# A post-norm layer with a delta-rule scan: the copy for the exponents in a PSUM bank, GpSimd without a wait for them, y's transposes ahead of the residual

## The chip, the cores and the metric

The kernel runs on one core of a Trainium2 chip. The metric is device time in microseconds (us) of one execution, as the median of several runs. TensorE is the matmul engine (PE in the profile; PEld are its weight loads), VectorE is DVE, ScalarE is ACT, GpSimd is POOL, SyncE is SP and here only issues DMAs.

## The reference

One layer over x of shape (16, 512, 128), fp32: linear attention by a delta rule with 16 heads of 8, a gated MLP, and an fp8-quantised linear layer, with a layer norm behind each of the two residual sums.

```
# attention block (x0 = hidden states)
xn = rmsnorm(x0, ln1)
q, k = l2norm(silu(xn @ Wq)), l2norm(silu(xn @ Wk))      # per head, dk = 8
v, beta = silu(xn @ Wv), sigmoid(xn @ Wb)
for each token t:                                        # state Sm: 8 x 8 per head and batch row
    Sm = Sm + beta_t * k_t (v_t - Sm k_t)^T ;  o_t = Sm q_t
h = x0 + o @ Wo
y = rmsnorm(h, ln2)
h = h + (silu(y @ Wg) * (y @ Wu)) @ Wd                   # 128 -> 512 -> 128
x1 = layernorm(x0 + h)
# fp8 block
xq = clip(x1 / input_scale, -448, 448).astype(float8_e4m3fn) * input_scale
out = layernorm(x1 + xq @ (w8 * weight_scale)^T + bias)
```

## The kernel before

The 512 tokens of each of the 16 batch rows are cut into 16 segments of 32 tokens; a segment is one tile of 16 x 32 = 512 tokens, which lies as 128 x (4 x 128) by tokens or, transposed, as 128 x 512 by features. The scan over the tokens is sequential: segment s follows s-1.

`body(s, ...)` of each engine is one iteration, in program order; the engines meet by semaphores alone, all placed by hand. An iteration holds work of many segments: the scan of s on VectorE, the projections of s+2 and the transposes of s+3 ahead of it, the attention's output of s-1, the gated MLP of s-2, the first layer norm and the copies for the quantisation of s-3, the quantised linear layer of s-4, the last norm of s-5. In the texts "segment s" is the iteration s, as VectorE's scan has it. `first_segments` fills this pipeline; `last_segments(a, b, c, d)` with segments 12 to 15 empties it, written out by hand.

VectorE's `body` has 56 slots, 7 for each of 8 chunks of 4 tokens (products L1486, sum L1491, outer products L1493, four state updates L1502). Other work is put into slots: the eleven steps of one reciprocal square root for all norms of the iteration in `NORM_SLOTS` 1 to 14, the products of gate and up for the third and fourth block of the MLP in slots 36 and 39 (`gated`, L1462), the exponents for the quantisation in slot 45 (`exponents`, L1403).

GpSimd's `body(s)` computes, in this order: the second half of the read-out of s-1 (products of states and q, `read_out`, L304), the rest of the quantisation of s-4 (L1236, L1239, L1242), the rows for the scan of s+1 (L324 and on, from VectorE's norm), the MLP's first two blocks (L1248, from ScalarE's `pool_gate` and `pool_up`), the clip (L1231), the solve of s+1 (L356, L359, three pairs), and the first half of the read-out of s. TensorE sums the read-out's products over eight planes (`sum_read_out`, L525).

The fp8 rounding is done in fp32: `scale_xs` on ScalarE makes two copies of x1, `xs` scaled by 1/input_scale, and `xs_round` scaled by 2^20 more (L908, L910). `exponents` on VectorE masks the exponent bits of `xs_round` into `magic`, GpSimd limits `magic`, adds it to xs and subtracts it again, and so rounds to the fp8 grid.

There are eight PSUM banks. `ps_g[0]` holds in turn the projection of q, xq's transposes (`ps_q`), and the gate of MLP blocks 0 and 2; `ps_g[1]` the projection of v, y's transposes and the up of blocks 0 and 2; `ps_x` and `ps_p` gate and up of blocks 1 and 3, `ps_x` also the transposes of xn. `ps_h` collects the residual x (`add_residual_h`, L665), then the attention's output.

SyncE issues all loads, stores and exchanges through DRAM in order; the stores of the last segment are shared with ScalarE (`store_rows` with ranges of four rows). In `last_segments`, `add_bias_apart` (L1269) makes w1b, which TensorE adds by `add_w1b_apart` ahead of the linear layer.

Of the kernel before, what the change touches and what calls it, by code (L numbers as in the profile page):

```python
# [53 lines left out]
def build(nc, x, Wq, Wk, Wv, Wb, Wo, ln1, ln2, Wg, Wu, Wd, W8, bias, iscale, wscale, out):  # L54
# [35 lines left out]
    with ctx:  # L90
# [279 lines left out]
        def _(sp):  # L370
# [118 lines left out]
            sp.wait_ge(last_yout_ok, 2)  # L489
            store_rows(sp, NSEG - 1, xh, range(R // 2), last_stored)  # L490
            sp.wait_ge(y_stored[0], NSEG // 2 * (16 * R))
# [5 lines left out]
        def _(pe):  # L497
# [153 lines left out]
            def project(n, i):  # L651

                w = (wk, wq, wv, wb)[i]
                if i == 0:
                    pe.wait_ge(xT_ok, n + 1)
                elif i < 3:
                    wait(pe, silu_ok, done(n - 4) * FC)
                    wait(pe, act_ok, done(n - 4) * VC)
                else:
                    pe.wait_ge(qkv_ok, n * 5 + 1)  # L660
                mm(projection_banks[i][0:w.shape[1], :], w[:], xT[:], start=True, stop=True).then_inc(proj_ok, 1)  # L661
# [87 lines left out]
            def body(s, par, pair_of, has):  # L749
# [12 lines left out]
                if has(-4):  # L762
                    wait(pe, qkv_ok, done(s + 3) * 5 - 3)
                    transpose_xq(s - 4, done(s - 2))
                if has(-1):
                    add_residual_h(s - 1, done(s - 4))
                if has(-2):
                    wait(pe, qkv_ok, done(s + 3) * 5 - 2)
                    transpose_y(s - 2)
                if has(-2):  # L770
                    for c in range(FC):
                        gate_up(s - 2, c, done(s - 3))
# [64 lines left out]
        def _(sc):  # L837
# [67 lines left out]
            def scale_xs(n):  # L905
# [3 lines left out]
                           scale=isc_inv[:, 0:1]).then_inc(xs_ok, 1)  # L909
                activation(xs_round[:], w1[n % 2][:].rearrange("p j d -> p (j d)"), ACT.Copy,  # L910
                           scale=isc_round[:, 0:1]).then_inc(xr_ok, 1)
# [88 lines left out]
            def last_yout_half(n):  # L1000
# [8 lines left out]
                sc.wait_ge(last_yout_ok, 2)  # L1009
                store_rows(sc, n, xh, range(R // 2, R), last_stored)  # L1010

# [96 lines left out]
            def body(s, par, pair_of, has):  # L1108
# [37 lines left out]
                if has(-2):  # L1146
                    silu_gate(s - 2, 2)
                if has(3):
                    scale_xn(s + 3, norm_end[s])
# [18 lines left out]
            def last_segments(a, b, c, d):  # L1168
# [11 lines left out]
                silu_gate(c, 2)  # L1180
                scale_xs(b)
                silu_gate(c, 3)
                last_h(d)
# [5 lines left out]
                last_w(c, "z14", z[c % 2])  # L1189
                scale_xs(c)  # L1190
                last_silu(d, 2)
                last_yout(a - 1, "r11", r[(a - 1) % 2])
# [18 lines left out]
        def _(pool):  # L1211
# [59 lines left out]
            def body(s, par, pair_of, has):  # L1271
# [20 lines left out]
                if has(0):  # L1292
                    if s < LAST:
                        wait(pool, exp_ok, s - 2)
                    read_out(s, par, 0)

            def last_segments(a, b, c, d):
# [6 lines left out]
                gated(c, 0)  # L1304
                gated(c, 1)
                clip(b)
                quantise(b)
                add_bias_apart(b)
                clip(c)
                quantise(c)  # L1310
                add_bias_apart(c)

# [7 lines left out]
        def _(dve):  # L1320
# [77 lines left out]

            def exponents(n):

                dve.wait_ge(xr_ok, n + 1)
                wait(dve, quant_ok, n * QUANT_OPS)
                V.tensor_scalar(magic[:].bitcast(I32), xs_round[:].bitcast(I32), EXPONENT_BITS, HALF_MORE,  # L1403
                                ALU.bitwise_and, ALU.bitwise_or).then_inc(exp_ok, 1)
# [135 lines left out]
            def last_segments(a, b, c, d):  # L1540
# [8 lines left out]
                gated(c, 3)  # L1549
                exponents(b)  # L1550
                moments("r12", r[a % 2], r_ok, a + 1)
                whole_norm("h15", ((ssh_ok, d + 1),), ((y_ok, d),))
                add_z(c)
# [4 lines left out]
                last_norm("r11", "r12")  # L1558
                exponents(c)
                last_gated(d, 2)  # L1560
# [99 lines left out]
```

## Time and profile before

| | |
|---|---|
| median of 3 runs | 600.09 us (595.47, 600.09, 600.88) |
| profiled execution, its own time | 600.45 us |
| its span, first to last instruction | 598.7 us |
| mean granted TensorE clock | 0.936 |
| VectorE busy | 531.2 us |
| TensorE busy, weight loads | 488.6 us, 307.8 us |
| GpSimd busy | 458.6 us |
| ScalarE busy | 411.9 us |

All times of rows are microseconds from the start of the span, for one execution. A segment takes 30 to 33 us: the scan of segment 0 begins at 37 us, that of segment 15 at 512, and the part after the scan at 545. A bracket at a row's end says how long its engine sat idle before it and what released it; rows of one engine may overlap, since an instruction begins while the one before it drains.

### The profile page before, as it was taken

How to read it: one execution, taken by the hardware profiler on the slowest of the kernel's cores; microseconds unless marked ns; L12 is line 12 of the kernel's file. 1: busy time of each engine (PE TensorE's matmuls, PEld its weight loads, DVE VectorE, ACT ScalarE, POOL GpSimd, SP SyncE). 2: the span in 40 equal slices, each digit the busy share in tenths (PEclk: the TensorE clock that was granted, in tenths of full speed). 3: DMA queues.
4: the chain of work that ended last, by engine and by line, in shares of the span. 5: the costliest groups of instructions: out<-in, count | busy, mean ns of one | idle time of the engine just before them, and what ended most of it. 6: DMA issues, size and time to landing. Idle time of an engine off the chain costs nothing.

```text
span 598.7 us, 9044 instructions
## 1 busy us (share of the span) xinstructions
PE 488.6 (82%) x2153; PEld 307.8 (51%) x2153; DVE 531.2 (89%) x1421; ACT 411.9 (69%) x1282; POOL 458.6 (77%) x334
## 2 busy tenths in 40 slices
PE   3654457979799989898989899898989788789881
PEld 1211334555555655564646465656555565648551
DVE  2589999999998999999999999999999999977666
ACT  4662343758669788888887878889696838274474
POOL 1008787896989998999899998999899989756430
PEclk9766677989999999999999999999999989799997
DMA  5856063543608071726364645536170803030112
GB/s 136 167 116 139 0 95 95 81 110 58 132 18 166 24 139 52 129 79 100 107 95 115 94 113 83 125 61 131 35 146 27 156 17 72 1 71 19 18 35 54
DMA packets 205716, 51.07 MB, mean 85 GB/s; under 512 B 163168, under 2 KB 205408, under 8 KB 205664
## 3 DMA queue, kind: packets, MB, share of 16 engines
q1 hardware_dynamic: 205088, 50.24, 41.3%
q8 instruction: 18, 0.29, 0.2%
q14 instruction: 34, 0.28, 0.2%
q10 hardware_dynamic: 576, 0.26, 0.2%
HBM read 27.93 MB, written 22.54 MB: 84 GB/s over the span
## 4 chain that ended last, share of the span: by engine, by line
DVE 41%; PE 31%; POOL 12%; issue 8%; ACT 6%; DMA 0%; ACTq 0%; DVEq 0%; POOLq 0%
PE ps_p L525 12%; DVE states L1502 11%; DVE outer_bank L1493 7%; DVE ws_prod L1486 7%; POOL qs_prod L304 6%; DVE scan_bank L1491 6%; PE ps_z L665 3%; POOL solve_tmp L356 2%; POOL wu_rows L359 2%; DVE act L1462 2%; PE ps_g L541 2%; PE ps_x L661 2%; PE ps_h L665 2%; PE ps_p L542 2%; PE ps_g L542 2%
## 5 line engine op out<-in xcount | busy, mean ns | idle before, releaser
L1502 DVE TENSOR_TENSOR states<-states,outer_bank 128x128 f32<-128x128 f32 x512 | 145.4, 284 | 11.6
L525 PE MATMUL ps_p<-qs_prod,ident 128*128 128x256 f32 x496 | 126.7, 413 | 34.2 <-POOL qs_prod L304 33.0
L304 POOL TENSOR_TENSOR qs_prod<-states,qn_rows 128x2048 f32<-128x2048 f32 (+1 forms) x32 | 142.9, 4486 | 3.6 <-DVE magic L1403 2.2
L525 PEld LDWEIGHTS ps_p<-qs_prod,ident 128*128 128x128 f32 x496 | 101.9, 209 | 68.2 <-POOL qs_prod L304 44.4
L1491 DVE TENSOR_REDUCE scan_bank<-ws_prod 128x64 f32<-128x576 f32 x128 | 97.2, 760 | 3.3
L1486 DVE TENSOR_TENSOR ws_prod<-scan_bank,states 128x512 f32<-128x512 f32 x128 | 88.4, 690 | 5.0
L1493 DVE TENSOR_TENSOR outer_bank<-scan_bank,kb_rows 128x512 f32<-128x512 f32 x128 | 89.1, 696 | 2.8
L359 POOL TENSOR_TENSOR wu_rows<-wu_rows,solve_tmp 128x768 f32<-128x768 f32 (+2 forms) x45 | 58.0, 1290 | 3.5
L1248 POOL TENSOR_TENSOR act<-pool_gate,pool_up 128x512 f32<-128x512 f32 x30 | 38.1, 1276 | 23.3 <-ACT pool_up L865 19.6
L696 PE MATMUL ps_z<-wd,act 128*128 128x128 f32 x448 | 53.1, 277 | 1.0 <-DVE act L1462 1.0
L356 POOL TENSOR_TENSOR solve_tmp<-pair,wu_rows 128x768 f32<-128x768 f32 (+2 forms) x45 | 48.3, 1072 | 5.5 <-DVE pair L1511 3.1
L696 PEld LDWEIGHTS ps_z<-wd,act 128*128 128x128 f32 x448 | 51.2, 192 | 1.6 <-DVE act L1462 1.5
L324 POOL TENSOR_TENSOR qn_rows<-raw,rs 128x512 f32<-128x512 f32 x16 | 23.2, 1449 | 34.4 <-DVE ws_prod L1630 34.4
L324 POOL TENSOR_TENSOR wu_rows<-raw,rs 128x512 f32<-128x512 f32 x15 | 21.8, 1450 | 27.4 <-DVE rs L1368 15.0
L1042 ACT ACTIVATE betaT<-ps_x 16x512 f32<-16x512 f32 x16 | 9.4, 586 | 47.0 <-PE ps_x L661 47.0
L502 PE MATMUL ps_x<-ident,xn 128*128 128x128 f32 x64 | 12.4, 326 | 34.4 <-ACT xn L847 20.3
L541 PE MATMUL ps_g<-yT,wg 128*128 128x512 f32 x60 | 32.2, 618 | 9.6 <-ACT yT L898 9.6
L1162 ACT ACTIVATE ws_prod<-wu_rows 128x512 f32<-128x512 f32 x15 | 17.2, 1146 | 22.3 <-POOL wu_rows L359 22.2
L343 POOL TENSOR_TENSOR pair_prod<-wu_rows,kb_rows 128x384 f32<-128x384 f32 (+2 forms) x45 | 31.3, 723 | 1.2
L856 ACT ACTIVATE o_lane<-ps_p 128x256 f32<-128x256 f32 x32 | 19.4, 607 | 16.5 <-PE ps_p L525 14.5
L541 PE MATMUL ps_x<-yT,wg 128*128 128x512 f32 x60 | 30.6, 592 | 0.0
L542 PE MATMUL ps_g<-yT,wu 128*128 128x512 f32 x60 | 30.6, 592 | 0.0
(221 smaller groups left out, 1141.6 us busy)
## 6 DMA issues: line engine op xcount, KB each, us to landing
d_qkv<-qkvT SPq DMA_DIRECT2D x48, 256.0 KB, 4.4
raw<-d_qkv SPq DMA_DIRECT2D x32, 384.0 KB, 3.8
xr<-in_L_attn_hidden_states SPq DMA_DIRECT2D x64, 64.0 KB, 2.0
d_o<-o_lane SPq DMA_DIRECT2D x16, 256.0 KB, 2.2
oT<-d_o SPq DMA_DIRECT2D x16, 256.0 KB, 3.1
xa<-in_L_attn_hidden_states SPq DMA_DIRECT2D x62, 64.0 KB, 2.3
out<-yout SPq DMA_DIRECT2D x60, 64.0 KB, 2.0
d_stat<-ssT SPq DMA_DIRECT2D x32, 32.0 KB, 2.1
```

The costliest lines, as they stand in the source:

```text
L304: return tensor_tensor(qs_prod[half][:, :, cols].rearrange("p k (t s v) -> p t s v k", s=SL, v=DK), states[:, t0:t0 + count].rearrange("p ...
L324: return tt(dst[:, :, :, 0:DK], raw[:, which].rearrange("p s d t -> p t s d"), per_token(r), ALU.mult)
L356: tt(tmp, coef.unsqueeze(4).broadcast_to(shape), wc[:, :, j:j + 1].broadcast_to(shape), ALU.mult).then_inc(solve_ok, 1)
L359: tt(wc[:, :, j + 1:C], wc[:, :, j + 1:C], tmp, ALU.subtract).then_inc(solve_ok, 1)
L525: last = mm(ps_o, ident[:], qs_prod[half][:, k, :], start=(k == 0), stop=(k == DK - 1))
L541: mm(to_gate[:], wg[:, c * P:(c + 1) * P], yT[:], start=True, stop=True)
L542: mm(to_up[:], wu[:, c * P:(c + 1) * P], yT[:], start=True, stop=True).then_inc(gu_ok, 1)
L696: last = mm(ps_z[:, j * P:(j + 1) * P], act[:, c, j * P:(j + 1) * P], wd[:, c, :], start=False, stop=(j == J - 1 and c == FC - 1))
L1486: V.tensor_tensor(ws_prod[par][:, t0:t0 + C, :, :, 0:DK], w_chunks[:, c % 2 * C:c % 2 * C + C].unsqueeze(3).broadcast_to([P, C, SL, DK, DK ...
L1491: V.tensor_reduce(nu, ws_prod[par][:, t0:t0 + C], AX_X, ALU.add).then_inc(scan_ok, 1)
L1493: V.tensor_tensor(outer.rearrange("p c (s v k) -> p c s v k", s=SL, v=DK), nu.unsqueeze(4).broadcast_to([P, C, SL, DK, DK]), kb_rows[par][ ...
L1502: V.tensor_tensor(states[:, t0 + i, :], states[:, (t0 + i - 1) % T, :], outer[:, i, :], ALU.subtract).then_inc(scan_ok, 1)
```

## The change

- `scale_round` takes the second copy out of `scale_xs`. In `body` it stands behind the SiLU of the third gate (`silu_gate(s - 2, 2)`), waits for it, and writes into its PSUM bank `ps_g[0]`. `exponents` reads it there. The projections of q and v, which write `ps_g`, wait for the exponents of n - 5. In `last_segments` the copy still goes to `xs_round` in SBUF.
- GpSimd's wait for the exponents ahead of the first half of the read-out is gone.
- On TensorE, y's transposes stand ahead of the residual x (`add_residual_h`).
- In the part after the scan: `add_bias_apart` ahead of the clip for two segments on GpSimd; the norm h15 ahead of the moments r12 on VectorE; of the last segment's stores SyncE issues one and ScalarE three, not two and two.

```
@@ sync, last segments
-            store_rows(sp, NSEG - 1, xh, range(R // 2), last_stored)
+            store_rows(sp, NSEG - 1, xh, range(1), last_stored)
@@ tensor, project
                 elif i < 3:
+                    wait(pe, exp_ok, n - 5)
                     wait(pe, silu_ok, done(n - 4) * FC)
                     wait(pe, act_ok, done(n - 4) * VC)
@@ tensor, body
                     transpose_xq(s - 4, done(s - 2))
-                if has(-1):
-                    add_residual_h(s - 1, done(s - 4))
                 if has(-2):
                     wait(pe, qkv_ok, done(s + 3) * 5 - 2)
                     transpose_y(s - 2)
+                if has(-1):
+                    add_residual_h(s - 1, done(s - 4))
@@ scalar, scale_xs
                 activation(xs[:], w1[n % 2][:].rearrange("p j d -> p (j d)"), ACT.Copy,
                            scale=isc_inv[:, 0:1]).then_inc(xs_ok, 1)
-                activation(xs_round[:], w1[n % 2][:].rearrange("p j d -> p (j d)"), ACT.Copy,
+
+            def scale_round(n, dst):
+                activation(dst[:], w1[n % 2][:].rearrange("p j d -> p (j d)"), ACT.Copy,
                            scale=isc_round[:, 0:1]).then_inc(xr_ok, 1)
@@ scalar, last store, body, last segments
-                store_rows(sc, n, xh, range(R // 2, R), last_stored)
+                store_rows(sc, n, xh, range(1, R), last_stored)
                 if has(-2):
                     silu_gate(s - 2, 2)
+                if has(-3):
+                    sc.wait_ge(silu_ok, (s - 2) * FC + 3)
+                    scale_round(s - 3, ps_g[0])
                 scale_xs(b)
+                scale_round(b, xs_round)
                 scale_xs(c)
+                scale_round(c, xs_round)
@@ gpsimd, body, last_segments
                 if has(0):
-                    if s < LAST:
-                        wait(pool, exp_ok, s - 2)
                     read_out(s, par, 0)
                 gated(c, 1)
+                add_bias_apart(b)
                 clip(b)
                 quantise(b)
-                add_bias_apart(b)
+                add_bias_apart(c)
                 clip(c)
                 quantise(c)
-                add_bias_apart(c)
@@ vector
-            def exponents(n):
+            def exponents(n, rounded=ps_g[0]):
-                V.tensor_scalar(magic[:].bitcast(I32), xs_round[:].bitcast(I32), EXPONENT_BITS, HALF_MORE,
+                V.tensor_scalar(magic[:].bitcast(I32), rounded[:].bitcast(I32), EXPONENT_BITS, HALF_MORE,
-                exponents(b)
+                exponents(b, xs_round)
+                whole_norm("h15", ((ssh_ok, d + 1),), ((y_ok, d),))
                 moments("r12", r[a % 2], r_ok, a + 1)
-                whole_norm("h15", ((ssh_ok, d + 1),), ((y_ok, d),))
-                exponents(c)
+                exponents(c, xs_round)
```

ScalarE in the middle of a steady iteration, from xs to the fourth gate (gate<-ps_g is the SiLU of the third block, gate<-ps_x of the fourth), before and then now:

```order
L908 ACTIVATE xs<-w_1,isc_inv 128x512
L910 ACTIVATE xs_round<-w_1,isc_round 128x512
L847 ACTIVATE yout<-r,nmean_rs,rs 128x128 x4
L868 ACTIVATE gate<-ps_g 128x512
L847 ACTIVATE xn<-xa,rs 128x128 x4
L868 ACTIVATE gate<-ps_x 128x512
```

```order
L909 ACTIVATE xs<-w_1,isc_inv 128x512
L848 ACTIVATE yout<-r,nmean_rs,rs 128x128 x4
L869 ACTIVATE gate<-ps_g 128x512
L913 ACTIVATE ps_g<-w_1,isc_round 128x512
L848 ACTIVATE xn<-xa,rs 128x128 x4
L869 ACTIVATE gate<-ps_x 128x512
```

The second copy moved from ahead of yout and the third gate to between the third gate and xn.

TensorE in a steady iteration, from the second half of the sums to the first gate, before and then now:

```order
L525 MATMUL ps_p<-qs_prod,ident 128x256 x8
L502 MATMUL ps_g<-identh,xq 128x128 x4
L665 MATMUL ps_h<-xr,ident 128x512
L502 MATMUL ps_g<-ident,y 128x128 x4
L541 MATMUL ps_g<-yT,wg 128x512
```

```order
L525 MATMUL ps_p<-qs_prod,ident 128x256 x8
L502 MATMUL ps_g<-identh,xq 128x128 x4
L502 MATMUL ps_g<-ident,y 128x128 x4
L666 MATMUL ps_h<-xr,ident 128x512
L541 MATMUL ps_g<-yT,wg 128x512
```

The residual moved behind y's transposes, next to the first gate's matmul.

GpSimd behind its last products with the gates, where w1b is the copy with the bias, before and then now:

```order
L1248 TENSOR_TENSOR act<-pool_gate,pool_up 128x512 x2
L1231 TENSOR_SCALAR xs<-xs 128x512
L1236 TENSOR_SCALAR magic<-magic 128x512
L1239 TENSOR_TENSOR xs<-xs,magic 128x512
L1242 TENSOR_TENSOR xq<-xs,magic 128x512
L1269 TENSOR_TENSOR w1b<-w_1,bias_b 128x512
```

```order
L1256 TENSOR_TENSOR act<-pool_gate,pool_up 128x512 x2
L1277 TENSOR_TENSOR w1b<-w_1,bias_b 128x512
L1239 TENSOR_SCALAR xs<-xs 128x512
L1244 TENSOR_SCALAR magic<-magic 128x512
L1247 TENSOR_TENSOR xs<-xs,magic 128x512
L1250 TENSOR_TENSOR xq<-xs,magic 128x512
```

The addition of the bias moved from behind the quantisation of its segment to ahead of it.

## Rows read from the trace of the kernel before

**Rows 1.** The page, busy us, share of the span and instructions of each engine.

```profile
PE 488.6 (82%) x2153; PEld 307.8 (51%) x2153; DVE 531.2 (89%) x1421; ACT 411.9 (69%) x1282; POOL 458.6 (77%) x334
```

**Rows 2.** The page, granted TensorE clock in tenths, span in 40 slices.

```profile
PEclk9766677989999999999999999999999989799997
```

**Rows 3.** Timeline of VectorE: start us, us, engine, line, operation, count, [idle <-releaser].

```profile
182.40 0.69 DVE L1462 TENSOR_TENSOR act<-gate,ps_g 128x512 f32<-128x512 f32 x1 [1.00 <-ACT gate L868]
...
278.57 0.69 DVE L1462 TENSOR_TENSOR act<-gate,ps_g 128x512 f32<-128x512 f32 x1 [0.25 <-ACT gate L868]
...
284.19 0.90 DVE L1403 TENSOR_SCALAR magic<-xs_round 128x512 int32<-128x512 int32 x1
285.01 0.92 DVE L1502 TENSOR_TENSOR states<-states,outer_bank 128x128 f32<-128x128 f32 x3
...
291.98 0.30 DVE L1389 TENSOR_SCALAR rs<-scan_bank 128x144 int32<-128x144 int32 x1
...
310.32 0.68 DVE L1462 TENSOR_TENSOR act<-gate,ps_g 128x512 f32<-128x512 f32 x1
...
312.23 0.68 DVE L1462 TENSOR_TENSOR act<-gate,ps_p 128x512 f32<-128x512 f32 x1
...
315.93 0.42 DVE L1403 TENSOR_SCALAR magic<-xs_round 128x512 int32<-128x512 int32 x1
```

**Rows 4.** Timeline of GpSimd, segments 5, 7 and 14.

```profile
221.80 9.08 POOL L304 TENSOR_TENSOR qs_prod<-states,qn_rows 128x2048 f32<-128x2048 f32 x2 [0.36 <-DVE magic L1403]
...
284.08 0.73 POOL L359 TENSOR_TENSOR wu_rows<-wu_rows,solve_tmp 128x256 f32<-128x256 f32 x1
...
507.45 9.03 POOL L304 TENSOR_TENSOR qs_prod<-states,qn_rows 128x2048 f32<-128x2048 f32 x2 [0.36 <-DVE magic L1403]
```

**Rows 5.** Waits: engine line <- releaser: us in total, times, longest.

```profile
DVE act L1462 <- ACT gate L868: 9.0, 11, 2.8
```

**Rows 6.** Timeline of ScalarE, segment 8 and the part after the scan.

```profile
298.90 1.26 ACT L847 ACTIVATE y<-h,rs 128x128 f32<-128x128 f32 x4
...
307.45 0.72 ACT L910 ACTIVATE xs_round<-w,isc_round 128x512 f32<-128x512 f32 x1
308.06 1.64 ACT L847 ACTIVATE yout<-r,nmean_rs,rs 128x128 f32<-128x128 f32 x4
309.60 0.58 ACT L868 ACTIVATE gate<-ps_g 128x512 f32<-128x512 f32 x1
...
311.24 0.59 ACT L868 ACTIVATE gate<-ps_x 128x512 f32<-128x512 f32 x1
...
562.94 1.28 ACT L847 ACTIVATE y<-h,rs 128x128 f32<-128x128 f32 x4 [2.23 <-DVE rs L1368]
```

**Rows 7.** Timeline of TensorE, segments 8 and 9.

```profile
299.93 1.08 PE L665 MATMUL ps_h<-xr,ident 128*128 128x512 f32 x2
300.84 0.60 PE L502 MATMUL ps_g<-ident,y 128*128 128x128 f32 x4
302.13 1.13 PE L541 MATMUL ps_g<-yT,wg 128*128 128x512 f32 x2 [0.69 <-ACT yT L898]
...
321.50 3.72 PE L525 MATMUL ps_p<-qs_prod,ident 128*128 128x256 f32 x16 [0.27 <-POOL qs_prod L304]
...
343.69 0.63 PE L502 MATMUL ps_x<-ident,xn 128*128 128x128 f32 x4 [1.82 <-ACT gate L868]
```

**Rows 8.** Timeline of TensorE, segment 3.

```profile
129.25 5.29 PE L525 MATMUL ps_p<-qs_prod,ident 128*128 128x256 f32 x16 [2.48 <-POOL qs_prod L304]
```

**Rows 9.** Timeline of GpSimd, the part after the scan.

```profile
563.18 1.26 POOL L1269 TENSOR_TENSOR w1b<-w,bias_b 128x512 f32<-128x512 f32 x1
```

**Rows 10.** Timeline of TensorE, the part after the scan.

```profile
564.50 1.13 PE L665 MATMUL ps_h<-w1b,ident 128*128 128x512 f32 x2 [1.10 <-POOL w1b L1269]
```

**Rows 11.** Timeline of the end: DMAs that ScalarE and SyncE issue.

```profile
594.91 0.90 ACTq L290 DMA_DIRECT2D out<-xh  x2
595.96 0.93 SPq L290 DMA_DIRECT2D out<-xh  x2
```

## The prediction

> **What bounds the kernel now.** I read the page's busy shares first [rows 1]: VectorE is busy 89% of the span, TensorE 82%, GpSimd 77%. No engine idles much, so what counts is which one waits in the steady segments. VectorE's timeline of two neighbouring segments [rows 3] shows the two sorts that alternate from segment 6 to 13. In segment 7 the exponents' instruction starts at 284.19 and the next instruction at 285.01, 0.82 us later; in segment 8 the exponents start at 315.93, take 0.42 us, and the products with the gates (310.32 and 312.23) show no wait. From exponents to exponents that is 31.74 us, of which VectorE waits for nothing: it sets the pace. GpSimd's timeline [rows 4] shows where the 0.82 comes from: its last subtraction of the solve runs from 284.08 to 284.81, the VectorE instruction beside it takes 0.90 instead of 0.42 us, and GpSimd's read-out behind it then starts 0.36 us late, as the brackets at 221.80 and 507.45 have it, both released by the exponents. The read-out of one segment feeds TensorE's sums, these ScalarE's gates, and these VectorE's products at slots 36 and 39 of the next segment; a late read-out thus comes back as a wait of VectorE a segment later. The list of waits has 9.0 us of these in 11 places, the longest 2.8 in segment 15 [rows 5]. In a steady segment it is 0.25 (278.57), in segment 4 it is 1.00 (182.40) [rows 3]; segments 3 to 5 hold about 2.5 of the 9.0.
>
> TensorE is close behind. Its sums start 0.27 us after the engine is free (321.50 [rows 7]), so a TensorE that loses 0.27 us or GpSimd's 31 us round that gets longer would be the next bound.
>
> **The exponents from PSUM.** The instruction now reads 512 elements in PSUM. The nearest row is the seed step of the norm, the same operation on integers from PSUM to SBUF: 144 elements in 0.30 us. The product at 310.32, which also reads PSUM, takes 0.68 us for 512, so the 368 elements more cost 0.38, and the exponents should take 0.68. An instruction here overlaps the next by 0.08 (0.90 long, the next 0.82 behind) [rows 3], so it holds the engine for 0.60 us. The lower end is 0.33 us (no price for PSUM at all), the upper 0.82 (the stall stays). I take 0.60, which is the same form's row. A segment then takes 31.74 - 0.82 + 0.60 = 31.52 us, in every segment that has no wait. Segments 6 to 14 took from the read-out at 221.80 to that at 507.45, 285.65 us for nine [rows 4], or 31.74 each; now 283.7. **Gain: 1.9 us.** Half of it is the 0.25 us waits that stop; the faster sort of segment loses 0.27 us each time.
>
> The Trainium skill, VectorE: DVE Perf Modes, section Why PSUM operands drop a tier, says that an fp32 operation with a PSUM operand runs one element a cycle, and the trace agrees: 368 elements more take 0.38 us. The same page's section on the TRN2 errata prices a PSUM source 62 cycles above an SBUF source; by that alone, an estimate from the page, nine segments would gain 0.6 us less. The seed step's row reads PSUM itself and so holds whatever PSUM costs.
>
> **GpSimd without the wait.** The read-out follows the solve directly, 0.36 us earlier where it waited. In steady segments this is not a gain by itself: VectorE is the bound. It is what keeps the gates early.
>
> **The copy of xs moved on ScalarE.** Before, xs_round (307.45, the next at 308.06: 0.61 us) stood ahead of yout and the third gate's SiLU [rows 6]. It now stands behind that SiLU and waits for it, so the SiLU (309.60) comes 0.61 us earlier, and VectorE's product at slot 36 may start 0.61 us earlier. The fourth gate's SiLU (311.24, 1.64 us behind the third) now comes behind the copy as well: SiLU 0.58, a hand-over of 0.1 (0.06 from GpSimd to TensorE at 564.44 [rows 9, 10]), copy 0.6, and xn 1.17, which is the 1.64 less a SiLU's 0.47, together 2.45 us behind the third. With the third 0.61 earlier that is 0.2 us later than it was, less what TensorE gives (next part, 0.4). VectorE needs it at slot 39, 1.9 us behind slot 36: in a steady segment slot 36 itself has about 1 us to spare and the fourth gate 0.4; where slot 36 waits, slot 39 waits 0.5 us more. No row shows ScalarE writing to PSUM. I bound the copy by 0.5 us (PSUM to SBUF, the SiLU's 0.47 from start to start) and 0.72 (xs_round in full) and take 0.6, that of the same source.
>
> The Trainium skill, ScalarE: Activation LUTs, section Step-by-step, calls PSUM the faster target for ScalarE. By that the copy would take the lower end, the fourth gate would be 0.1 us earlier, and the sum the same; no run here shows it yet.
>
> **y's transposes ahead of x on TensorE.** Before: the residual matmuls (299.93, two passes, 0.91 us), y's transposes (300.84), then 0.69 us of waiting for yT [rows 7]. Now the residual lies in that wait. But the transposes can't start at 299.93: y is ready at 298.90 + 1.26 = 300.16 [rows 6]. From 300.2 on: transposes 0.6 to 300.85, residual 0.86 to 301.7, while ScalarE copies yT to 301.5. The gates start at about 301.75 instead of 302.13: **0.4 us earlier** on the way to GpSimd's products and ScalarE's gates. In steady segments it is cover, not gain. If it brought nothing, slot 36 would still have 0.5 us to spare.
>
> **Where waits stood: segments 3 to 5.** Here the round GpSimd, TensorE, ScalarE, GpSimd sets the pace, and TensorE's sums run at a lower granted clock (5.29 us at 129.25 instead of 3.72 at 321.50, behind 2.48 us of idle time [rows 2, 7, 8]; segment 4's are alike). The shorter exponents give 3 x 0.22 = 0.66 us. The third gate comes 0.9, 1.3 and 1.7 us earlier (0.61, and 0.3 to 0.4 in each round), against a VectorE that is also ahead by up to 1.1; with 0.3 to 0.5 us of new waiting at slot 39 in each, the 2.5 us of waits shrink by 0.45. **Gain: 1.1 us.** The next late thing there is the fourth gate.
>
> **Segment 15 and the turn to the tail.** VectorE's wait of 2.8 us shrinks by 1.0, but TensorE, which has hardly a gap there, must finish add, linear, sums and down ahead of y's transposes for segment 14. It follows ScalarE's copy of h, which comes behind the fourth gate: 0.2 to 0.4 earlier. **Gain: 0.4 us.**
>
> **The tail.** w1b of segment 13 is added before its clip and quantise instead of behind them. Before, TensorE had finished the down product at 563.40 and waited 1.10 us for w1b, 563.18 + 1.26 = 564.44 on GpSimd [rows 9, 10]. Now w1b is done some 6 us sooner, and the squares of h and add_r, the other things that this matmul waits for, are done by then as well. y's transposes behind it need y, ready at 562.94 + 1.28 = 564.22 [rows 6], just as TensorE gets to them (563.40 + 0.96); the moved norm h15 makes y 0.15 us earlier. From there TensorE is without a gap to the last down product, and the rest hangs on it. The clips behind the moved additions start 0.4 to 0.8 us later, which the wait for the exponents hides; uncovered, they would take 0.4 back. **Gain: 1.1 us.**
>
> **The last stores.** SyncE comes to its two at 595.96, after the stores of yout, and takes 0.93 us; ScalarE's two start at 594.91 and take 0.90 [rows 11]. With one and three, SyncE issues its last at 595.96 and not 596.43, ScalarE at about 595.8. **Gain: 0.46 us.**
>
> **Sum.** 1.9 + 1.1 + 0.4 + 1.1 + 0.5 = 5.0 us. The profiled execution took 600.45 us (span 598.7), 0.4 above the median of the three runs, 600.09; I take the gain off the median: 595.1 us, 0.8% less.
>
> **Rivals.**
> (a) The stall stays: the exponents still write to SBUF beside GpSimd, and that alone may cost the 0.82. Against it: the seed step at 291.98, PSUM to SBUF, runs while GpSimd works and takes its plain 0.30. Then segments stay at 31.74: 5.0 less 1.9 and 0.66 leaves 2.4 us, 597.7.
> (b) The hand-over on ScalarE is dear. The fourth gate, and with it the xn transposes (which waited for it, 343.69, 1.82 us [rows 7]), have 0.2 us gained against before, and TensorE some 0.3 to spare. Beyond 0.5 us above my estimate each 0.1 costs 0.1 in each of 12 segments; a copy 0.8 us dearer than I think gives 3.6 us back, 598.7.
> (c) The other side: TensorE's clock. It waits 1.82 us before the xn transposes now and by my sum 2.0 afterwards, since the gates end 0.4 us earlier and the release only 0.2. After 2.48 us of idle the sums ran at the lower clock, after 1.8 us they did not. If 2.0 is enough, a fall costs 5.3 - 3.72 = 1.6 us less the 0.3 of slack, 1.3 in each of 12 segments: 15.6 - 5.0 = 10.6 us more, 610.7. It decides somewhere between 1.8 and 2.5 us of idle.
> (d) More than forecast: one of the two falls of the clock at segments 3 and 4, or the long one at 15, goes as TensorE comes earlier. Each is worth 1.6 to 3 us: 592.5.
>
> **Chances.** Forecast 0.58, (a) 0.12, (b) 0.08, (c) 0.06, (d) 0.16. The range takes in (d), (a), (b) and the bounds of the costs: 590.5 to 602. About 1% (6 us) is what a measurement of this kernel tells from no change, as the three runs lie 5.4 us apart. The forecast lies just inside it, so faster by over 1%: 0.38, within 1%: 0.55, slower: 0.07.
>
> **What would show it.** In the profile after: exponents of 0.68 us in every segment, next instruction 0.6 behind; no wait of the read-out; segments of 31.5 us, all alike; the third gate's SiLU 1.0 us earlier against the read-out, the fourth 0.2; TensorE's wait for yT gone; no wait for w1b at the tail; SyncE with one last store. I am wrong if VectorE waits at slot 39 in steady segments, if the granted clock falls between 180 and 470 us, or if the copy takes over 1 us.

## The result and the profile after

The changed kernel took 592.16 us (median of 15 runs, 591.63 to 594.55); the kernel before took 597.74 in 15 runs (595.41 to 600.88). The ratio is 0.992, 95% interval 0.990 to 0.994: 0.8% faster, as forecast in size. The runs of the kernel before come in two sorts, near 596 and near 600 us (the profiled one, 600.45, is of the second), so its median hangs on how many of each there are: in the three later sets, of 17 to 23 runs, it is 596.25 to 596.52, and against those the changed kernel is 4.1 to 4.4 us faster, not 5.6. The profiled execution took 591.79 us, its span is 590.1 us against 598.7.

The page's busy line and granted clock, which answer to [rows 1, 2]:

```profile
PE 489.2 (83%) x2153; PEld 309.1 (52%) x2153; DVE 530.2 (90%) x1421; ACT 413.8 (70%) x1282; POOL 457.2 (77%) x334
...
PEclk9776577999799999998999999899999979899995
```

VectorE is still the busiest and has lost 1.0 us of work. In the clock's line two new slices of 8 stand in the steady part, where [rows 2] has 9 throughout.

VectorE's timeline in segments 7 and 8 (start us, us, engine, line, operation, count, [idle <-releaser]), against [rows 3], and below it the waits for the gates, against [rows 5]:

```profile
274.14 0.68 DVE L1468 TENSOR_TENSOR act<-gate,ps_g 128x512 f32<-128x512 f32 x1
...
279.74 0.68 DVE L1409 TENSOR_SCALAR magic<-ps_g 128x512 int32<-128x512 int32 x1
...
287.01 0.31 DVE L1387 TENSOR_SCALAR scan_bank<-sumsq 128x144 f32<-128x144 f32 x1 [0.41 <-ACT zz L848]
306.16 0.68 DVE L1468 TENSOR_TENSOR act<-gate,ps_g 128x512 f32<-128x512 f32 x1
308.07 0.68 DVE L1468 TENSOR_TENSOR act<-gate,ps_p 128x512 f32<-128x512 f32 x1
311.76 0.68 DVE L1409 TENSOR_SCALAR magic<-ps_g 128x512 int32<-128x512 int32 x1
```

```profile
DVE act L1468 <- ACT gate L869: 2.6, 3, 1.9
```

The exponents take 0.68 us from PSUM, neither product waits, and the waits for gates are 2.6 us instead of 9.0. But from exponents to exponents (279.74 to 311.76) it is 32.02 us, not 31.52: there is a new wait of 0.41 us for ScalarE's zz at 287.01. TensorE's timeline of segments 7 and 8 shows what is behind it, against [rows 7]:

```profile
264.14 0.63 PE L502 MATMUL ps_g<-ident,y 128*128 128x128 f32 x4 [0.18 <-issue]
264.60 1.02 PE L666 MATMUL ps_h<-xr,ident 128*128 128x512 f32 x2
265.46 1.11 PE L541 MATMUL ps_g<-yT,wg 128*128 128x512 f32 x2
...
275.44 0.63 PE L502 MATMUL ps_x<-ident,xn 128*128 128x128 f32 x4 [1.97 <-ACT gate L869]
275.91 1.64 PE L666 MATMUL ps_h<-w,ident 128*128 128x512 f32 x2
277.34 1.91 PE L748 MATMUL ps_h<-bias_b,ident 128*128 128x512 f32 x2
279.05 1.14 PE L688 MATMUL ps_h<-w8part,xqT 128*128 128x128 bf16 x12
...
307.91 0.63 PE L502 MATMUL ps_x<-ident,xn 128*128 128x128 f32 x4 [1.97 <-ACT gate L869]
```

The wait for yT is gone (265.46 has no bracket). The wait ahead of the xn transposes has grown from 1.82 to 1.97 us. Behind the one at 275.44 two fp32 matmuls take 1.64 and 1.91 us; the like instructions at 264.60 and 265.46 take 1.02 and 1.11. The stretches behind the two waits (window, length, busy time and count of each engine, granted clock, DMA share, GB/s):

```profile
276.00:279.60 3.60, 3.60 (x11) 1.51 (x11) 3.43 (x8) 1.62 (x9) 3.37 (x4) 0.54 0.14 22
307.90:311.50 3.60, 3.59 (x26) 2.54 (x27) 3.46 (x8) 2.55 (x14) 3.37 (x4) 1.00 0.22 36
```

The first ran at a granted clock of 0.54, so nearly all of it at the lower level, 1.2 GHz of 2.4; the second, behind an equally long wait, at 1.00. This happened in segments 7 and 10 (from 276 and 372 us on); the segments behind them take 32.01 and 31.79 us, the others 31.51 to 31.69. TensorE's results come late, and ScalarE, which reads them, with it:

```profile
272.31 0.58 ACT L869 ACTIVATE gate<-ps_g 128x512 f32<-128x512 f32 x1
272.93 0.69 ACT L913 ACTIVATE ps_g<-w,isc_round 128x512 f32<-128x512 f32 x1
273.55 1.26 ACT L848 ACTIVATE xn<-xa,rs 128x128 f32<-128x128 f32 x4
274.72 0.57 ACT L869 ACTIVATE gate<-ps_x 128x512 f32<-128x512 f32 x1
...
280.27 0.28 ACT L848 ACTIVATE r<-ps_h 128x128 f32<-128x128 f32 x1 [2.66 <-issue]
...
311.05 0.28 ACT L848 ACTIVATE r<-ps_h 128x128 f32<-128x128 f32 x1 [0.97 <-issue]
```

The copy into PSUM holds ScalarE 0.62 us (272.93 to 273.55); the fourth gate's SiLU comes 2.41 us behind the third (forecast 2.45). The reading of ps_h waits 2.66 us behind the slow matmuls and 0.97 in the next segment.

GpSimd's read-outs of segments 5 and 14, with no bracket now [rows 4], the last subtraction of a solve between them, and its w1b in the tail, against [rows 9]; then TensorE's sums in segment 15 and its w1b matmul [rows 10]; then the last stores [rows 11]:

```profile
217.50 9.09 POOL L304 TENSOR_TENSOR qs_prod<-states,qn_rows 128x2048 f32<-128x2048 f32 x2
...
279.82 0.73 POOL L359 TENSOR_TENSOR wu_rows<-wu_rows,solve_tmp 128x256 f32<-128x256 f32 x1
...
502.56 9.05 POOL L304 TENSOR_TENSOR qs_prod<-states,qn_rows 128x2048 f32<-128x2048 f32 x2
...
549.09 1.28 POOL L1277 TENSOR_TENSOR w1b<-w,bias_b 128x512 f32<-128x512 f32 x1
```

```profile
507.16 5.41 PE L525 MATMUL ps_p<-qs_prod,ident 128*128 128x256 f32 x16 [3.33 <-POOL qs_prod L304]
...
555.93 1.02 PE L666 MATMUL ps_h<-w1b,ident 128*128 128x512 f32 x2
```

```profile
586.39 1.40 ACTq L290 DMA_DIRECT2D out<-xh  x3
587.43 0.45 SPq L290 DMA_DIRECT2D out<-xh  x1
```

From read-out to read-out nine segments took 285.06 us, against 285.65: 0.6 less, where 1.9 was forecast. TensorE's wait for w1b is gone. The last issue is at 587.43, 2.6 us ahead of the span's end, as the one at 596.43 was 2.3 ahead of it.

Where the 8.6 us between the two spans lie, by the traces (a segment goes from the scan's first instruction to the next one's; the last three stretches meet at TensorE's first y transpose for segment 14 and at its matmul of w1b):

```
stretch                              before   after   less
start to scan                         37.24   36.70   0.54
segments 0 to 2                       90.97   90.90   0.07
segments 3 to 5                       98.20   94.50   3.70
segments 6 to 14                     285.65  284.68   0.97
segment 15, to y's transposes         33.13   31.17   1.96
from there to w1b's matmul            19.31   17.99   1.32
from there to the end                 34.23   34.13   0.10
```

### The profile page after: what moved, and what is told of

It is laid out like the page before. It is cut to its first block and busy times, and to the rows that moved or that the text cites. A ratio compares the mean times of both kernels' runs of the same rounds, so it can differ in the third digit from the quotient of the medians.

```text
span 590.1 us, 9032 instructions
## 1 busy us (share of the span) xinstructions
PE 489.2 (83%) x2153; PEld 309.1 (52%) x2153; DVE 530.2 (90%) x1421; ACT 413.8 (70%) x1282; POOL 457.2 (77%) x334
## 5 line engine op out<-in xcount | busy, mean ns | idle before, releaser
L525 PE MATMUL ps_p<-qs_prod,ident 128*128 128x256 f32 x496 | 122.4, 403 | 27.2 <-POOL qs_prod L304 26.0
L525 PEld LDWEIGHTS ps_p<-qs_prod,ident 128*128 128x128 f32 x496 | 99.4, 203 | 59.3 <-POOL qs_prod L304 35.3
L697 PE MATMUL ps_z<-wd,act 128*128 128x128 f32 x448 | 56.2, 286 | 4.5 <-DVE act L1468 4.5
L697 PEld LDWEIGHTS ps_z<-wd,act 128*128 128x128 f32 x448 | 54.4, 202 | 5.0 <-DVE act L1468 5.0
L542 PE MATMUL ps_p<-yT,wu 128*128 128x512 f32 x60 | 30.6, 592 | 0.0
```

What stands on the lines that cost most here:

```text
L525: last = mm(ps_o, ident[:], qs_prod[half][:, k, :], start=(k == 0), stop=(k == DK - 1))
L542: mm(to_up[:], wu[:, c * P:(c + 1) * P], yT[:], start=True, stop=True).then_inc(gu_ok, 1)
L697: last = mm(ps_z[:, j * P:(j + 1) * P], act[:, c, j * P:(j + 1) * P], wd[:, c, :], start=False, stop=(j == J - 1 and c == FC - 1))
```

## The experiments

Ten kernels ran. The time of each is a median with its range; the ratio is to the kernel before in runs on the same chip, over all of them, and is not the quotient of two medians. Differences between two of the ten kernels, or to the changed kernel, are often between sets of runs on different chips; the kernel before differs by up to 0.3 us between these sets.

**The copy alone.**

```
before, with: scale_round behind silu_gate(s - 2, 2) into ps_g[0],
exponents from ps_g[0], project's wait for exp_ok;
-                    if s < LAST:
-                        wait(pool, exp_ok, s - 2)
y's transposes, the tail and the last stores stay as before
```

> The kernel before with the copy in the PSUM bank, the exponents read from there and GpSimd's wait gone; y's transposes, the tail and the last stores as before. If VectorE's pace is what the copy changes (my account), exponents take 0.68 us in every segment, steady segments take 31.5 us and VectorE never waits at slot 36 there, since the third gate is still 0.6 us earlier; the gain is 2.5 to 4 us of the 5.6, so 594 to 595. Rival, all the gain comes from the tail and the lead-in: the time stays within 1 us of before, 597 to 598.5.

Measured: 598.61 us (595.86 to 601.79, 12 runs), ratio 1.002 (0.999 to 1.005). No gain at all, and the expectation failed. Its granted clock, TensorE in its segment 6, and VectorE behind it in segment 7:

```profile
PEclk9776687999899989899999999999989989799997
```

```profile
246.39 0.63 PE L502 MATMUL ps_x<-ident,xn 128*128 128x128 f32 x4 [1.97 <-ACT gate L869]
246.86 1.07 PE L666 MATMUL ps_h<-w,ident 128*128 128x512 f32 x2
247.77 1.87 PE L748 MATMUL ps_h<-bias_b,ident 128*128 128x512 f32 x2
249.43 1.49 PE L688 MATMUL ps_h<-w8part,xqT 128*128 128x128 bf16 x12
```

```profile
257.89 0.31 DVE L1387 TENSOR_SCALAR scan_bank<-sumsq 128x144 f32<-128x144 f32 x1 [1.05 <-ACT zz L848]
```

Its undisturbed segments take 31.53 us, as forecast. But a wait of 1.97 us stands ahead of a fall of the clock in four segments, and the segment behind each is 1.0 to 1.5 us longer: segments 6 to 14 take 32.73, 32.99, 31.53, 31.64, 32.69, 31.53, 31.54, 32.56 and 31.53 us.

**All but y's order.**

```
-                if has(-2):
-                    wait(pe, qkv_ok, done(s + 3) * 5 - 2)
-                    transpose_y(s - 2)
                 if has(-1):
                     add_residual_h(s - 1, done(s - 4))
+                if has(-2):
+                    wait(pe, qkv_ok, done(s + 3) * 5 - 2)
+                    transpose_y(s - 2)
```

> The changed kernel with y's transposes behind the residual again. If the order on TensorE is only cover, steady segments stay at 31.5 us, TensorE's idle time ahead of the xn transposes goes from 1.97 back to about 1.6 us, and the two falls of the clock at 276 and 372 us go with it; the time is within 1.5 us of the changed kernel, 591 to 594. If the order carries the gain, the third gate comes too late for slot 36 and the time goes back by 3 us or more, to 595 or above.

Measured: 598.17 us (594.86 to 600.85, 12 runs), ratio 1.001 (0.999 to 1.004). Failed again: I had called the order cover, and without it nothing is left of the changed kernel's gain; the two differ by 6.0 us. Four of its segments 6 to 14 take 32.7 to 32.8 us, three of them behind a fall of the clock in the segment before; the fourth, segment 14, holds the fall that every one of the kernels has between 470 and 481 us. TensorE's row behind such a fall and VectorE's wait, beside 0.41 us in the changed kernel:

```profile
246.92 1.91 PE L748 MATMUL ps_h<-bias_b,ident 128*128 128x512 f32 x2
```

```profile
256.70 0.31 DVE L1387 TENSOR_SCALAR scan_bank<-sumsq 128x144 f32<-128x144 f32 x1 [0.91 <-ACT zz L848]
```

With y's transposes ahead, the TensorE work is earlier against the scan, and the like fall costs 0.3 to 0.5 us.

**The copy at its new place, but in SBUF.**

```
-                    scale_round(s - 3, ps_g[0])
+                    scale_round(s - 3, xs_round)
-            def exponents(n, rounded=ps_g[0]):
+            def exponents(n, rounded=xs_round):
```

> The changed kernel, but in the steady segments too the copy goes to SBUF, at its new place, and the exponents read it there; GpSimd does not wait. If the 0.90 us came from GpSimd working beside it, some exponents take 0.42 us and others 0.8 to 1.0, or more where the read-out is running, and segments take 31.3 to 31.8 us; the time is 0 to 2 us above the changed kernel's. If PSUM brought nothing but a dearer read, all take 0.42 us, segments 31.26, and the time falls by 2 us or more, to 590.

Measured: 592.05 us (591.48 to 593.48, 6 runs), ratio 0.991 (0.988 to 0.994), the same as the changed kernel. The steady exponents went by the second of the two expectations, the time by the first. VectorE and ScalarE in its segment 7:

```profile
280.56 0.42 DVE L1409 TENSOR_SCALAR magic<-xs_round 128x512 int32<-128x512 int32 x1
```

```profile
274.14 0.72 ACT L913 ACTIVATE xs_round<-w,isc_round 128x512 f32<-128x512 f32 x1
```

The exponents from SBUF take 0.42 us, and undisturbed segments 31.27 instead of 31.52. So the PSUM bank is no remedy here but a price of 0.25 us a segment. Two falls remain (segments 32.32 and 32.30, 1.0 us each, since the quicker scan has less to spare), and they eat what SBUF gives.

**The copy later, behind xT.**

```
-                if has(-3):
-                    sc.wait_ge(silu_ok, (s - 2) * FC + 3)
-                    scale_round(s - 3, ps_g[0])
@@ behind copy_xT(s + 3)
+                if has(-3):
+                    sc.wait_ge(silu_ok, (s - 2) * FC + 3)
+                    scale_round(s - 3, ps_g[0])
```

> The changed kernel with the copy to PSUM not between the third and the fourth gate but behind the copy of xT, where ScalarE waits 1 to 2.7 us for the linear layer anyway. My account: the fourth gate and the xn transposes come 0.6 us earlier, TensorE's idle time ahead of them falls from 1.97 to about 1.4 us, the clock does not fall between 180 and 470 us, every steady segment takes 31.5 us, and the time is 0.5 to 1.5 us below the changed kernel, 590.7 to 591.7. Rival: the falls come from something else and stay, and the time is the same, or above it, since the copy holds up the mean of r.

Measured: 592.13 us (590.85 to 592.53, 6 runs), ratio 0.990 (0.988 to 0.993). The fourth gate follows the third by 1.65 us again, and TensorE:

```profile
306.05 0.63 PE L502 MATMUL ps_x<-ident,xn 128*128 128x128 f32 x4 [1.21 <-ACT gate L869]
```

The waiting is 1.21 us instead of 1.97 (expected 1.4), there is no fall between 180 and 470 us, and the segments 6 to 14 take 31.53 us, one of them 31.65. Nine segments take 283.92 us, against the 283.7 that I had forecast for the change itself. What falls away there (0.8) comes back in segment 15, 31.25 us to the scan's end instead of 30.51, so that the median is the same: the falls went as expected, the 0.5 to 1.5 us of gain did not come.

**y's order alone.**

```
before, with transpose_y(s - 2) ahead of add_residual_h(s - 1, ...)
```

> The kernel before with nothing but y's transposes ahead of the residual. The theory after the first four runs: TensorE's order carries the gain, since it takes the round read-out, sums, gates, products 0.4 us below VectorE's, and the wait at slot 36 in every second segment was 0.34. Then slot 36 never waits in steady segments, the exponents take 0.42 us from SBUF, steady segments take 31.3 us instead of 31.74, and the time falls by 3 to 5 us, to 592 to 594. The theory of the prediction (the order is cover, the copy carries the gain): 0 to 1 us, 596 to 597.5.

Measured: 590.27 us (589.55 to 591.07, 6 runs), ratio 0.989 (0.985 to 0.992): two moved calls beat the whole change by 1.9 us, and the 592 to 594 that I had expected. VectorE, GpSimd and TensorE in its segment 8, and its clock:

```profile
304.36 0.68 DVE L1462 TENSOR_TENSOR act<-gate,ps_g 128x512 f32<-128x512 f32 x1
...
309.97 0.42 DVE L1403 TENSOR_SCALAR magic<-xs_round 128x512 int32<-128x512 int32 x1
```

```profile
310.07 0.91 POOL L359 TENSOR_TENSOR wu_rows<-wu_rows,solve_tmp 128x256 f32<-128x256 f32 x1
310.94 9.08 POOL L304 TENSOR_TENSOR qs_prod<-states,qn_rows 128x2048 f32<-128x2048 f32 x2
```

```profile
296.10 1.11 PE L541 MATMUL ps_g<-yT,wg 128*128 128x512 f32 x2
...
305.94 0.63 PE L502 MATMUL ps_x<-ident,xn 128*128 128x128 f32 x4 [1.83 <-ACT gate L868]
```

```profile
PEclk9776577999799999999999999999999979899996
```

The gate is in time in every segment from 6 to 13, so the exponents start 26.16 us into the segment instead of 26.51 in every second one. There they begin ahead of GpSimd's last subtraction (309.97, 310.07): they take 0.42 us and the subtraction 0.91. In [rows 3, 4] the subtraction began first (284.08, 284.19), took 0.73 and the exponents 0.90. The 0.82 us stall was a consequence of the 0.25 us wait at slot 36, which put the exponents 0.35 us later, and I had it the other way round. Segment 14 of this kernel, the one in which slot 36 does wait (0.75 us, behind the fall at 470 us), has the long exponents again, and takes 32.59 us:

```profile
498.57 0.89 DVE L1403 TENSOR_SCALAR magic<-xs_round 128x512 int32<-128x512 int32 x1
```

The Trainium skill, SBUF — State Buffer, section SBUF: two separate sides, says that GpSimd and a VectorE instruction of a mode that uses two ports share a pair of ports, which the one that starts first keeps to its end while the other is blocked. The four rows agree as to who pays: the first one keeps its plain time, the later one is longer, the exponents by 0.48 us and the subtraction by 0.18.

**The tail alone.**

```
before, with add_bias_apart ahead of clip for both segments on GpSimd
and whole_norm("h15", ...) ahead of moments("r12", ...)
```

> The kernel before with the addition of the bias ahead of the clip on GpSimd and the norm h15 ahead of the moments, nothing else. From y's transposes of segment 14 to the end the profile is 1.1 to 1.3 us shorter than before; the time is 595 to 596.5. If another path is close behind w1b, 0.3 us or less.

Measured: 596.34 us (594.81 to 599.70, 12 runs), ratio 1.000 (0.997 to 1.002). Its profile has the gain (18.04 us from y's transposes to w1b's matmul instead of 19.31), but the median, though inside the 595 to 596.5 expected, is 0.1 us below that of the kernel before in the same set (596.43) and doesn't show it: the runs of this kernel, like those of the one before, spread over 5 us. Its segments 3 to 5, where nothing differs from before, took 94.60 us against 98.20 in the profile of before.

**The late copy with the old y order.**

```
the copy behind copy_xT(s + 3), still into ps_g[0], and
add_residual_h(s - 1, ...) ahead of transpose_y(s - 2)
```

> The changed kernel with the copy to PSUM behind the copy of xT, and y's transposes behind the residual again. It tells whether the falls of the clock took the gain of the first two kernels: they stood where the fourth gate was late and TensorE sat idle for 1.96 us ahead of the xn transposes. If so, this idle time is 1.4 us here, the clock does not fall between 180 and 470 us, all steady segments take 31.5 us and the time is 593 to 595, against 598.2 with the copy between the gates. If the round itself is too long without the order on TensorE, waits at slot 36 stay and the time is 597 or more.

Measured: 592.83 us (591.59 to 596.65, 8 runs), ratio 0.993 (0.990 to 0.996). Against all but y's order (598.17) only the copy's place differs, and it is worth 5.3 us: the wait ahead of the xn transposes is 1.21 instead of 1.96, no fall in the steady stretch, segments of 31.53, and a time just below the 593 to 595 expected. y's order is worth 6.0 us beside the early copy, 0.7 beside the late one (592.83 against 592.13), and 6.2 in the kernel before (596.43 against 590.27). And against the kernel before this kernel is 3.6 us faster, 1.3 of which is the tail: the third gate that comes earlier is a remedy for slot 36 as well, as long as the copy doesn't hold up the fourth. In the steady segments the two remedies do the same work, so their gains don't add up.

**Late, and in SBUF.**

```
the changed kernel, with the copy behind copy_xT(s + 3) into xs_round:
-                    wait(pe, exp_ok, n - 5)
+                    scale_round(s - 3, xs_round)
-            def exponents(n, rounded=ps_g[0]):
+            def exponents(n, rounded=xs_round):
```

> The changed kernel with the copy behind the copy of xT and to SBUF, the exponents reading SBUF, no wait for them on TensorE's projections or on GpSimd. If VectorE meets GpSimd's short instructions only, the exponents take 0.42 us, steady segments 31.27 us without a fall of the clock, 12 x 0.26 = 3.1 us less than with PSUM: 588.5 to 589.5, faster than both kernels. If the stall comes back without the late gate, exponents take 0.8 to 0.9 and segments 31.75: 594.

Measured: 589.03 us (588.19 to 589.74, 6 runs), ratio 0.986 (0.983 to 0.990): 3.1 us less than the changed kernel. Each of the two repairs by itself gave nothing. Together the segments 6 to 14 are 31.28 us (one 31.38), 281.59 for nine:

```profile
279.20 0.42 DVE L1407 TENSOR_SCALAR magic<-xs_round 128x512 int32<-128x512 int32 x1
...
310.48 0.42 DVE L1407 TENSOR_SCALAR magic<-xs_round 128x512 int32<-128x512 int32 x1
```

**The change without its tail**, since alone it had stayed unclear.

```
 clip(b); quantise(b); add_bias_apart(b); clip(c); quantise(c); add_bias_apart(c)
 moments("r12", ...); whole_norm("h15", ...)
```

> The change without its order in the part after the scan: w1b is added behind the quantisation again, and the norm h15 stands behind the moments r12 again. Theory A (the tail's 1.3 us of the profile is real time, and it was only hidden in the spread where it was tried alone): from the start of y's transposes for segment 14 to w1b's matmul 19.3 us as before, not 18.0, and a median 1.1 to 1.3 us above the changed kernel's 592.2, so about 593.4. Theory B (what is won there is lost behind it): the stretch is 19.3 but the time stays at 592.2.

Measured: 593.71 us (592.47 to 595.21, 12 runs), ratio 0.994 (0.991 to 0.996), 1.55 above the changed kernel by the medians and 0.8 by the means (593.6 and 592.8), so between theories A and B the times alone decide little. The profiles decide for the stretch: from y's transposes to w1b's matmul it is 19.27 to 19.33 us in the four kernels with the old order and 17.98 to 18.05 in the eight with the new one. TensorE's row with the old wait:

```profile
556.89 1.12 PE L666 MATMUL ps_h<-w1b,ident 128*128 128x512 f32 x2 [1.12 <-POOL w1b L1277]
```

**y's order with tail and stores.**

```
before, with transpose_y ahead of add_residual_h, the tail's order, and
the last stores as range(1) on SyncE and range(1, R) on ScalarE
```

> The kernel before with three parts of the change: y's transposes ahead of the residual, the order of the tail, the last stores one and three. The copy stays in SBUF ahead of the third gate, GpSimd's wait stays. Theory A (the parts add up): 590.3, which y's order alone gave, less 1.3 for the tail and 0.1 for the stores: 588.9. Theory B (the tail gives nothing in the whole, as when it was tried alone): 590.3. In both, segments of 31.27 us and no fall of the granted clock between segments 6 and 14.

Measured: 588.81 us (587.55 to 589.88, 6 runs), ratio 0.985 (0.981 to 0.988), 1.46 below y's order alone (1.6 by the means). That is the tail and the stores together, as theory A has it: the parts add up. With the late SBUF copy (589.03) it is the fastest version, and it needs no copy moved. The xn transposes:

```profile
306.48 0.63 PE L502 MATMUL ps_x<-ident,xn 128*128 128x128 f32 x4 [1.82 <-ACT gate L868]
```

## Why the prediction was right in size and wrong in its parts

**The total** of 5.0 us held: 592.16 against 597.74 is 5.6, and 4.1 to 4.4 against the later sets of the kernel before. The 595.1 itself was 2.9 too high, since 2.35 of that is the start, a median of three runs of 600.09 that fifteen runs put at 597.74 and the later sets at 596.25 to 596.52.

**"Exponents from PSUM", 1.9 us in segments 6 to 14.** Its quantities came out: 0.68 us for the instruction, 31.52 for a segment without a wait. The nine segments still gained only 0.97, because two of them stood behind a fall of the clock (0.5 and 0.3 us) and two had 0.1 and 0.2 of rest. And the reason was wrong: the stall was no property of the SBUF source. With the gate in time it vanishes from the steady segments and the same instruction takes 0.42, in four kernels (the early and the late SBUF copy, y's order alone and with the tail). By itself, with the copy between the gates, this part gave nothing.

**"GpSimd without the wait", no gain by itself.** The brackets are gone. y's order with the wait left in has the read-out right behind the solve too (310.07 + 0.91, 310.94), and no kernel here differs in this wait alone; no run shows a gain from it.

**"The copy moved on ScalarE."** Copy 0.62 from start to start (forecast 0.6), fourth gate 2.41 us behind the third (2.45); against the read-out of segment 5 the third gate comes 1.1 us earlier than before (1.0) and the fourth 0.4 (0.2); no wait at slot 39: right. What I gave too little weight is the price of the fourth gate's delay on TensorE, next.

**Rival (c), the clock.** I gave it 0.06, put the point between 1.8 and 2.5 us of idle, and counted on all segments or none. It is real, and it is the other half of this change. That the copy between the gates brings the falls is shown: with the copy later they are gone, with y's order (late copy) and without it. What length of wait it takes is only seen side by side. Wherever the wait ahead of the xn transposes was 1.96 or 1.97 us (the changed kernel, the copy alone, no y order, SBUF early, no tail), two to four falls stood between 180 and 470 us; wherever it was 1.84 or less (the kernel before, the late copies, y's order alone and with the tail, the tail alone), none did. But only 14 of the 37 waits of 1.96 or 1.97 had a fall behind them. What picks the segment stays open. My price, 1.3 us for a fall, was good without y's order (1.0 to 1.5) and too high in the changed kernel (0.3 and 0.5; without its tail 0.2 to 0.5; with the exponents from SBUF again 1.0). I had named a fall between 180 and 470 us as a sign of being wrong, and there were two.

**"In steady segments it is cover, not gain."** This failed most. In the kernel before, y's order alone takes away the wait at slot 36 and with it the stall: 2.8 us in segments 6 to 14 (282.86 instead of 285.65) and 2.2 to the scan's end in segment 15 (30.48 instead of 32.66). The term of 0.4 us was there (the third gate's SiLU ends 20.33 us into a segment instead of 20.86); I had given the 0.5 us to spare at slot 36 to the moved copy, which also brings it, and so counted y's order as the spare one. Of two remedies for one wait, the one with side effects got the credit. With it falls the first step of the prediction, that VectorE waits for nothing there and "sets the pace": it waited at slot 36 in five of the nine segments, and an order on TensorE, which takes no work off VectorE, shortened them.

**Segments 3 to 5, 1.1 us.** The profiles show 3.70, but the tail alone, identical to before in this part, shows 3.60. So nearly all of it is where the clock fell in the profiled run of before (the sums at 129.25 [rows 8]; in the changed kernel's run they took 3.72 us behind 1.08 of idle). The segments are now 31.47 to 31.52; those of the tail alone 31.23, 31.29 and 32.09. By these two profiles that part of the change is worth 0.1 here, not 1.1.

**Segment 15, 0.4 us.** Measured 1.96. The sums there took 5.41 us instead of 6.73, and VectorE's wait at slot 36 fell from 2.8 to 0.22:

```profile
526.61 0.69 DVE L1468 TENSOR_TENSOR act<-gate,ps_g 128x512 f32<-128x512 f32 x1 [0.22 <-ACT gate L869]
```

The copy alone has 32.42 us to the scan's end, y's order alone 30.48. But what one kernel loses in segment 15 another loses in segment 14, so the two are better taken together: 64.8 us before, 62.2 now, 64.0 with the copy alone, 63.1 with y's order alone. Of the 2.5 us less, y's order alone gives 1.7 and the copy alone 0.8.

**The tail, 1.1 us.** 1.32 by the profile, and 1.3 in three other pairs of kernels that differ in it; 1.55 as a difference of medians (0.8 of means), 1.46 together with the stores, nothing where it was tried alone. Right by the profiles, and the rows that priced it were the most direct ones, one wait with its releaser [rows 10].

**The last stores, 0.46 us.** Only 0.1 from xh to the end of the span. SyncE issues one store, as forecast, but its issue ended the execution no earlier: the last issue stands 2.6 us ahead of the end, where it stood 2.3. This part wasn't tried alone.

The account: forecast 1.9 + 1.1 + 0.4 + 1.1 + 0.5; found in the profiles 1.0 + 3.7 (0.1 of it the change's) + 2.0 + 1.3 + 0.1, and 0.5 in the start, which differs as much between kernels that are alike there (36.4 to 37.3 us). That is 8.6 us, the difference of two profiled runs; without the 3.6 in segments 3 to 5 and the 0.5 it is 4.5, near the 4.1 to 4.4 of the later sets. The sum was met by errors that cancel: 0.9 and 1.0 us too much in the steady segments and in segments 3 to 5, 1.6 too little in segment 15.

## What to carry to other kernels

- When an instruction is slow only in some rounds, look first at what shifted it: here 0.35 us of lateness put it behind the other engine's instruction and cost 0.5 us more, and the cheap repair was the lateness (two calls in another order), not a new place for the data.
- If two edits both remove a wait, price each alone before the first is credited. A delay added to an engine that has time must be followed to who waits for it: the copy between the gates made TensorE's wait 0.15 us longer, the clock fell behind some of these waits, and the copy gave nothing when it stood alone.
- Compare a stretch of two profiles with a third kernel whose code is the same there: 98.2 and 94.6 us here tell how much of a difference is the run's.

## What the runs showed of the hardware

- In the steady segments the granted clock of TensorE fell to its lower level behind 14 of 37 waits of 1.96 or 1.97 us (five kernels, all with the copy between the gates), and behind none of the shorter ones, up to 1.84 us (seven kernels).
- VectorE's exponents, an integer instruction on 128x512 words of 4 bytes, took 0.42 us from SBUF and 0.68 from PSUM, but 0.90 from SBUF when GpSimd's instruction had begun 0.11 us before it; GpSimd's took 0.91 instead of 0.73 when VectorE's had begun 0.10 us before. The one from PSUM left it at 0.73.
- ScalarE's copy of 128x512 took 0.69 us to PSUM and 0.72 to SBUF; from start to start 0.62 both.
